# Layer 1 of a two-layer model: three additions of a constant moved from GpSimd to ScalarE

## What was changed

ScalarE does the additions of 1 (`kphi`, `qphi`) and of epsilon (`dq`) as `Identity` with a bias of one column, in fp32, with a count of its own, `achain`. GpSimd keeps the product `dq = qphi * kc`, the quotient and the low parts. On ScalarE the additions of the first half stand behind the first two Gelus, those of the second half ahead of the split of the next chunk's input; the second half of the last chunk is as it was.

```diff
-        KPHI, QPHI, DQ, DQE, QUOT = range(5)
-        NP = 5
+        DQ, QUOT = range(2)
+        NP = 2
+        KPHI, QPHI, DQE = range(3)
+        NA = 3
+        achain = sem("achain")
...
             # ScalarE
+                def features(c, f):
+                    for i, (to, u, step) in enumerate(((kphi, uk, UK), (qphi, uq, UQ))):
+                        s.wait_ge(dchain, dcount(c, f, step))
+                        nc.scalar.activation(to[:, f], u[:, f], ACT.Identity, bias=ones[:, 0:1]).then_inc(achain, 1)
+
+                def denominator(c, f):
+                    s.wait_ge(pchain, pcount(c, f, DQ))
+                    nc.scalar.activation(dq[:, f], dq[:, f], ACT.Identity, bias=eps1[:, :]).then_inc(achain, 1)
...
                 def body(c, is_first, is_last):
                     exponentials(c, 0)
                     gelu(c, range(2))
+                    features(c, 0)
                     if not is_first:
                         quotient_hi(c - 1, 1)
                     gelu(c, range(2, HALF))
+                    denominator(c, 0)
                     if not is_first:
                         for h in range(TPC // 2):
                             sigmoid(c - 1, h)
                     exponentials(c, 1)
                     gelu(c, range(HALF, HALF + 2))
                     if not is_last:
+                        features(c, 1)
                         ln.split_hi(s, c + 1, 0)
                     gelu(c, range(HALF + 2, NM1))
+                    if not is_last:
+                        denominator(c, 1)
                     if not is_first:
                         s.wait_ge(s_done, c * TPC)
                     quotient_hi(c, 0)
                     if not is_last:
                         ln.split_hi(s, c + 1, 1)
...
             # VectorE: sums, denominator
-                    v.wait_ge(pchain, pcount(c, f, KPHI))
+                    v.wait_ge(achain, acount(c, f, KPHI))
...
-                    v.wait_ge(pchain, pcount(c, f, DQE))
+                    v.wait_ge(achain, acount(c, f, DQE))
...
             # GpSimd: features
-                    for i, (to, u, step) in enumerate(((kphi, uk, UK), (qphi, uq, UQ))):
-                        p.wait_ge(dchain, dcount(c, f, step))
-                        nc.gpsimd.tensor_tensor(to[:, f], u[:, f], ones[:, :], ALU.add).then_inc(pchain, 1)
                     if normed:
                         ln.scale(p, c + 1)
                     p.wait_ge(dchain, dcount(c, f, KC))
-                    p.wait_ge(pchain, pcount(c, f, QPHI))
+                    p.wait_ge(achain, acount(c, f, QPHI))
                     nc.gpsimd.tensor_tensor(dq[:, f], qphi[:, f], kc[:, f], ALU.mult).then_inc(pchain, 1)
-                    p.wait_ge(pchain, pcount(c, f, DQ))
-                    nc.gpsimd.tensor_tensor(dq[:, f], dq[:, f], eps1[:, :].broadcast_to([P, CH]), ALU.add).then_inc(pchain, 1)
```

More of the change, by code:

```diff
@@ L981, in pcount, with acount @@
             return c * (KD * NP) + (f * NP + step + 1)
+        def acount(c, f, step):
+            return c * (KD * NA) + (f * NA + step + 1)
         def last_count(step, h=0):
@@ L1142, in _ @@
                 s.wait_ge(b0_in, 16)
+                s.wait_ge(set_, 2)
+                s.wait_ge(eps_set, 1)
                 run(s, body)
@@ L1322, in _ @@
                 nc.gpsimd.memset(eps1[:, :], ATT1_EPS).then_inc(eps_set, 1)
-                p.wait_ge(eps_set, 1)
-                p.wait_ge(set_, 2)
                 run(p, body)
```

## What the kernel has to compute

```python
def phi(x):
    return jax.nn.elu(x) + 1.0
q = phi(q)
k = phi(k)
kv_cumsum = jnp.cumsum(k * v, axis=2)
k_cumsum = jnp.cumsum(k, axis=2)
out = q * kv_cumsum / (q * k_cumsum + EPS)        # EPS = 1e-9
...
s = _L1_attn_ref(xn, W_qkv, W_out)
g = _silu(_L1_ffn_ref(xn, W0, bias0, W1, bias1))  # exact Gelu inside, 1024 hidden
x = x + s * g
```

## The kernel as it stood

| what | value |
|---|---|
| time, median of 3 runs (lowest, highest) | 701.67 us (701.38, 702.12) |
| span of the profiled execution | 700.0 us |
| busy over the whole span: PE, DVE, ACT, POOL | 599.9, 600.9, 414.7, 496.1 us |
| stretch 613.1 to 646.4 us, 33.3 us, one chunk's length: DVE, ACT, POOL, PE busy | 32.88, 17.57, 21.18, 27.64 us |
| granted TensorE clock in that stretch | 0.95 of full |
| POOL kphi + 1, qphi + 1, dq + epsilon: mean of one | 1266, 1265, 1306 ns |
| ACT rounding num to fp16 (128x512), mean of one | 629 ns |

### Its profile

The page is one execution under the profiler, slowest core; times in us unless marked ns, Lnnn a source line. Parts: engine busy times, 40 slices in busy tenths (PEclk is TensorE's granted clock), DMA queues, the critical chain, the costliest instruction groups (busy, mean ns, idle before and its releaser), DMA issues. The chain is left out here.

```text
span 700.0 us, 13160 instructions
## 1 busy us (share of the span) xinstructions
PE 599.9 (86%) x4376; PEld 406.1 (58%) x4376; DVE 600.9 (86%) x1060; ACT 414.7 (59%) x1547; POOL 496.1 (71%) x407
## 2 busy tenths in 40 slices
PE   4876679986999999999999999999998887978793
PEld 1353344554676766766776767666676745545461
DVE  5868966467799999999989999999998779999997
ACT  3413113456777777777777777776776563736451
POOL 3899981087888787878878878788787245565751
PEclk9989878999999999999999999999999999999996
DMA  8333130000000000000000000000000000000001
GB/s 283 122 120 121 60 120 0 1 2 0 2 1 1 0 0 0 0 0 0 0 0 0 0 0 0 0 0 0 0 0 0 2 7 1 1 0 30 8 23 61
DMA packets 8040, 16.94 MB, mean 24 GB/s; under 512 B 1104, under 2 KB 6224, under 8 KB 7120
## 3 DMA queue, kind: packets, MB, share of 16 engines
q1 hardware_dynamic: 8016, 16.63, 6.9%
HBM read 14.53 MB, written 2.10 MB: 24 GB/s over the span
## 5 line engine op out<-in xcount | busy, mean ns | idle before, releaser
L909 POOL TENSOR_TENSOR pr<-pr,rden 128x512 f32<-128x512 f32 x64 | 66.5, 1040 | 69.6 <-DVE rden L840 69.6
L606 PE MATMUL outb<-wo,cT 128*128 128x256 f16 x768 | 94.5, 273 | 10.3 <-DVE cT L798 10.2
L745 ACT ACTIVATE pr<-score_k,nmax 128x128 f32<-128x128 f32 x256 | 91.2, 384 | 18.2 <-DVE nmax L808 18.2
L591 PE MATMUL proj<-wq,xnT 128*128 128x512 f16 x384 | 93.8, 380 | 0.3 <-PEq L275 0.3
L733 ACT ACTIVATE sq<-proj 128x128 bf16<-128x128 f32 x256 | 67.2, 277 | 44.3 <-PE proj L591 44.3
L606 PEld LDWEIGHTS outb<-wo,cT 128*128 128x128 f16 x768 | 73.7, 98 | 32.6 <-DVE cT L798 18.0
L898 POOL TENSOR_TENSOR m<-m 128x512 f32<-128x512 f32 x64 | 84.1, 1315 | 2.9 <-DVE m L787 2.9
L901 POOL TENSOR_TENSOR m<-m,ss 128x512 f32<-128x512 f32 x64 | 66.5, 1040 | 5.0
L899 POOL TENSOR_TENSOR ss<-ss,mhalf 128x4 f32<-128x4 f32 x64 | 67.6, 1057 | 0.0
L726 ACT ACTIVATE qT<-turn_q 128x512 f16<-128x512 f32 x64 | 39.0, 610 | 43.7 <-PE turn_q L655 43.7
L745 ACT ACTIVATION_READ_ACCUMULATOR pr<-score_k,nmax 128x1 f32 x256 | 57.2, 224 | 0.0
(11 more groups left out here) (157 smaller groups left out, 1516.7 us busy)
## 6 DMA issues: line engine op xcount, KB each, us to landing
x_sb<-in_x SPq DMA_DIRECT2D x4, 512.0 KB, 8.3
raw<-in_wq SPq DMA_DIRECT2D x2, 1024.0 KB, 4.9
raw<-in_wo SPq DMA_DIRECT2D x2, 1024.0 KB, 4.8
raw<-in_wf SPq DMA_DIRECT2D x2, 1024.0 KB, 5.9
x<-x_sb SPq DMA_DIRECT2D x3, 512.0 KB, 2.9
gu_raw<-in_wgu SPq DMA_DIRECT2D x2, 704.0 KB, 6.0
rope<-in_cos_sin SPq DMA_DIRECT2D x1, 1024.0 KB, 12.7
raw<-in_wkv SPq DMA_DIRECT2D x2, 512.0 KB, 12.6
```

What stands on the lines that cost most here:

```text
L591: mm = e.matmul(bk[:, :], k.xnT[:, xs, kd, tokens(u)], w[:, ws, kd, cols], start=(kd == 0 and i == 0), stop=(kd == KD - 1 and i == 2))
L606: mm = e.matmul(out_b[u.b][:, 0:D], cT[:, cs, h].rearrange("p w q -> p (w q)"), k.wo[:, ws, u.g * G + h, :], start=(u.g == 0 and h == 0 an ...
L745: ex = nc.scalar.activation(pr[:, u.g, i, :], score_b[:, i * P:(i + 1) * P], ACT.Exp, bias=nmax[:, u.g, i:i + 1], accum_out=den[:, u.g, i: ...
L909: nc.gpsimd.tensor_tensor(pr[:, u.g], pr[:, u.g], rden[:, u.g].unsqueeze(2).broadcast_to([P, 4, P]), ALU.mult).then_inc(normed, 1)
```

## A guess before measuring

The prediction took VectorE to bound layer 1. Net of collisions it took +3 us for each of two middle chunks and +1.5 for the first and last, +9 us, giving 710.5 us, range 703 to 719.

## Timing with the edit

Change in run time: +0.49%.

The changed kernel took 704.89 us (median; 704.2 to 706.87), against 701.94 us for the kernel before. The ratio is 1.0049 with a 95% interval of 1.0033 to 1.0064: slower by half a per cent, or some 3 us. The profiled execution spans 702.4 us, against 700.0.

A forecast was written before the change was run, and what follows sets the result against it.

The forecast's parts named there:

- the forecast side: Whole kernel: slower than before, by 1.3%; chances 0.85 for slower, 0.05 for the same, 0.10 for faster.
- VectorE as the engine that bounds the stretch: Layer 1: VectorE bounds the kernel, busy for 32.9 of the 33.3 us of a steady chunk.
- Sigmoids late behind the epsilon pass: First half of a chunk: sigmoids end about 643.4, VectorE wanted them at 640.99, so 2.4 us lost.
- Split and down product late in the second half: Second half: additions wait for `uq` ahead of split and last two Gelus; VectorE's subtraction and TensorE's down product wait, 1.5 to 2 us.
- The collisions given back: Each half chunk: with three passes off GpSimd, VectorE's collisions end, giving back about 1 us.
- The sum, net of the collisions: Layer 1's four chunks: +3 us for each of the two middle ones, +1.5 for first and last, +9 us in all.
- The way to the other side: Layer 1: slack behind VectorE's reciprocals hides the waits, only collisions go, 1 us in seven halves, some 695 us; faster: chance 0.10.

## Review

### Why the direction was right and the size wrong

The change moved three additions of a constant in each half chunk from GpSimd to ScalarE. The main cause of its outcome: it gave VectorE, the engine that bounds layer 1, about 8 us by ending collisions with GpSimd and waits for it, and took about 11 us by placing waiting passes on ScalarE ahead of the sigmoids and the splits that VectorE needs. With the same three passes on ScalarE, but the sigmoids, the splits and the last Gelus ahead of those passes that stood in their way, the kernel took 694.37 us, against 704.89 for the changed kernel and 702.18 for the kernel before in that comparison. The forecast was 710.5 us, with a range of 703 to 719; the time lay in the range and on the forecast side, but the slowdown was 3 us, not 9.

**The forecast took VectorE as the engine that bounds the stretch: held.** Work that only TensorE waited for moved nothing: with the last two Gelus and the first split moved ahead of the additions, layer 1 shrank by 2.6 us in the profile, which is what VectorE had waited for the first split (2.4 us); TensorE's waits of 2.5 us for those Gelus added nothing.

**Sigmoids late behind the epsilon pass, 2.4 us a chunk: the cause held, the size was met partly by luck.** The trace shows VectorE idle 2.13, 2.13 and 2.56 us ahead of the gate, 6.8 us in the three chunks that have sigmoids there. With the epsilon pass alone moved behind the sigmoids the kernel took 699.14 us, 5.8 us less. But the chain on ScalarE and GpSimd that leads to the sigmoids ended at 641.4 in the third chunk and not at 643.4. The rounding of the previous chunk's quotient came at 632.4 instead of 634.1, since `uq` ended at 631.8 and not 632.8 (`eq` ahead of it took 0.41 us, not 1.37) and since only one of the two additions ran behind `uq`, the other beside it. GpSimd's variance step took 2.2 us instead of 3.1. The wait is of the forecast's size because VectorE too came earlier: it was ready for the gate at 639.3, where the forecast counted from the old start of the gate, 640.99. Against that old time the gate started only 0.4 us late. What VectorE gained ahead of the gate only made this wait longer, so to take 2.4 us against the old time and subtract the collisions ahead of the gate as well would count them twice; against a wait measured from VectorE's new time the subtraction is right, and so it is done below.

**Split and down product late in the second half, 1.5 to 2 us: the first split held, the rest did not.** VectorE waited 0.69 to 0.86 us for the first split, which stood behind the additions, as forecast. The down product on TensorE that was counted beside it cost nothing, as above. In its place VectorE waited 0.50 to 0.66 us for the second split, which stood behind the epsilon pass and which the forecast did not name. Together this is 1.2 us in the first chunk and 1.5 in each of the next two, near the forecast by luck in part. The last chunk has no splits.

**The collisions given back, about 1 us a half: too small by 1 to 1.5 us in all.** What came back is the waits that are new (11.0 us) less the loss of layer 1 in the profile (2.7 us): 8.3 us, against 7 for seven halves; the kernel with all waits moved puts it at 7.8. It lies unevenly: 1.5 to 1.9 us in each first half, 0.5 in each of the three second halves. The forecast looked at the scan `kc` alone, which did fall by 1.0 us in the first halves. But nearly all of this was lost again: `kvc` rose from 1.25 to 2.10 us, as GpSimd's low part of the previous chunk's quotient now runs there, and in the first chunk `carry` rose from 0.16 to 1.04. What is left came from elsewhere. The normalisation was the largest part: its four passes took 3.12 us while GpSimd multiplied and added epsilon, 2.3 us with the product alone, and 1.37 us in the first chunk, where GpSimd was done before it began. Waits for GpSimd's `kphi` of 1.14 and 0.49 us went in two chunks, `eq` fell by 0.96 us in one and the gate `g` from 1.52 to 0.69 us in the last. In the second halves `kc` gave back 0.66 us, from 1.93 to 1.27, and little else came. So the kind of gain was right, and that its size came near 1 us a half was partly luck.

**The sum, net of the collisions: this step failed.** The terms of the forecast add up to less than the forecast. Three waits for the sigmoids of 2.4 us and three for the splits of 1.75 are 12.5 us; less seven collisions of 1 us it is 5.5 us, about 707. The forecast took "+3" for each middle chunk where its own terms give 2.4 + 1.75 - 2 = 2.15, and "+1.5" for the first and the last, where they give -0.25 and 1.4. The first chunk has no sigmoids to be late (there is no chunk before it), so its first half is credit alone. Measured, the whole first chunk was 1.1 us faster than before, and this is the largest single miss, 2.6 us. The other chunks lost 1.3, 1.6 and 1.0 us. Of the 6.3 us between the +9 of the forecast and the +2.7 of layer 1 in the profile, 3.5 are this sum, and the rest are the sizes of the terms: 1.5 us fewer waits (11.0, not 12.5) and 1.3 us more credit.

**The way to the other side, some 695 us if VectorE had slack enough to hide the waits and only the collisions went: not what happened.** The condition failed, for VectorE was ready for the gate at 639.3 and stood 2.13 us. With the waits taken away by order the kernel stood at 694.4, close to that price, though the gain is made up as told above and not of 1 us in each scan.

**What stays open.** With the epsilon pass moved behind the sigmoids 1.3 of the 6.8 us did not come back in layer 1. The trace puts 1.0 us of it on the last half chunk, where GpSimd's last steps ran beside other instructions of VectorE's chain (`kvc` took 2.12 us and the product behind it 2.77, against 1.25 and 0.66 in the changed kernel, and `kc` 1.28 against 3.25); no run took these collisions away. With epsilon alone left on GpSimd and the additions of 1 on ScalarE the kernel took 703.85 us, about 4 us above what was expected from the waits; the trace shows that its second split was late for a second reason, TensorE's transposes behind late Gelus, and the same 1.0 us in the last half. The shares of the two additions and of epsilon in the credit were not separated further.

### What to carry to other kernels

Before a pass is moved to a less busy engine, find what it waits for and what stands behind it there: an engine in program order makes all that stands behind a wait as late as the wait. The price was 10.5 us here with passes of 0.72 us, in a kernel whose VectorE bounds it. Place such a pass behind everything that the bounding engine needs sooner, and try the order before judging the move. And sum a forecast stage by stage, the first and last turns of a loop by themselves, since they lack some of the waits and hold some of the gains. Last, count a gain of the bounding engine to the end: here `kc` gained 1.0 us and the next scan lost 0.85 of it, since GpSimd's work had moved under it.

### What the hardware showed

In these traces VectorE and GpSimd hold each other up for whole instructions, also where one of them is tiny. In the changed kernel GpSimd's product took 2.08 us, where it took 1.27 in the first half of the same chunk, and VectorE's multiplication of a single column, beside it, took 1.04:

```profile
653.15 2.08 POOL L1311 TENSOR_TENSOR dq<-qphi,kc 128x512 f32<-128x512 f32 x1 [4.96 <-DVE kc L1201]
```

```profile
654.20 1.04 DVE L1207 TENSOR_TENSOR carry<-kc,keep_sb 128x1 f32<-128x1 f32 x1
655.16 0.14 DVE L1207 TENSOR_TENSOR carry<-kvc,keep_sb 128x1 f32<-128x1 f32 x1
```

The first multiplication ends as GpSimd's product does (655.24 and 655.23), and the second, undisturbed, takes 0.14. The Trainium skill, SBUF — State Buffer, section "Who interferes with whom", says that a VectorE instruction with two SBUF inputs contends with a GpSimd instruction that reads SBUF, that one in a two-port mode contends with GpSimd too, that whoever comes second is blocked for the whole instruction, and that one with at most one SBUF input outside those modes does not contend. The traces agree: `kc` (two SBUF inputs) went from 2.25 to 1.24 us, while `uk` and `uq`, which read PSUM and one SBUF tensor, took 0.68 us throughout. The normalisation went from 3.12 us for four passes to 1.37 where nothing ran beside it; it reads one SBUF tensor, and no run here shows directly in which mode it ran.

On ScalarE an `Identity` with a column as bias took 0.72 us for 128x512 in fp32, where GpSimd took 1.27 for the same addition. It brought no table load: there were 19 loads in layer 1 before and after, of 1283 ns each. The Trainium skill, ScalarE: Activation LUTs, section "Table sets: the hidden batching unit", says that identity is in every table set; the trace agrees, as the passes stand between two Gelus with no load.
